# A second super's x moved earlier in head and queue, and layer-one sums and products in one PSUM bank, with four banks for D tiles

**Profiler page.** The page is one execution under the profiler, slowest core; times in us unless marked ns, Lnnn a source line. Parts: engine busy times, 40 slices in busy tenths (PEclk is TensorE's granted clock), DMA queues, the critical chain, the costliest instruction groups (busy, mean ns, idle before and its releaser), DMA issues.

```text
span 879.6 us, 15084 instructions
## 1 busy us (share of the span) xinstructions
PE 844.8 (96%) x3640; PEld 677.9 (77%) x3640; DVE 801.4 (91%) x2552; ACT 724.1 (82%) x2379; POOL 750.5 (85%) x692
## 2 busy tenths in 40 slices
PE   4879989999999999999999999999999999999998
PEld 3467868788787878878787887878788787878875
DVE  4369999999999999999999999999999999999965
ACT  3567978989898898988888898988898888888861
POOL 6577988989999898989999898999989899877861
PEclk9998999999999999999999999999999999999999
DMA  7782530706234170804417080531707053250000
GB/s 220 117 156 75 125 47 24 147 9 153 13 100 72 35 137 10 159 7 108 63 42 129 10 161 5 123 48 48 124 15 156 4 136 35 66 102 1 0 2 1
DMA packets 104827, 65.59 MB, mean 75 GB/s; under 512 B 79521, under 2 KB 90401, under 8 KB 100770
## 3 DMA queue, kind: packets, MB, share of 16 engines
q1 hardware_dynamic: 98530, 58.85, 34.1%
q0 software_dynamic: 4096, 2.11, 1.6%
q10 hardware_dynamic: 2112, 3.67, 1.2%
HBM read 59.43 MB, written 5.16 MB: 73 GB/s over the span
## 4 chain that ended last, share of the span: by engine, by line
PE 66%; DMA 9%; DVE 9%; SPq 7%; ACT 4%; issue 4%; POOL 0%; DVEq 0%; ACTq 0%
PE P L926 18%; PE P L929 18%; PE P L932 18%; DMA R<-x_dram 7%; DVE acc L803 5%; PE acc L919 3%; PE acc L920 3%; ACT t L608 3%; PE acc L921 3%; SPq L333 2%; SPq L361 1%; DMA x_dram<-x_sorted 1%; DVE z_lo L736 1%; SPq L348 1%; DVE zb L729 1%
## 5 line engine op out<-in xcount | busy, mean ns | idle before, releaser
L608 ACT ACTIVATE t<-P,xT 128x128 f32<-128x128 f32 x2048 | 585.3, 388 | 64.9 <-PE P L932 53.8
L453 POOL TENSOR_TENSOR t<-t 128x512 f32<-128x512 f32 x384 | 498.4, 1298 | 77.9 <-ACT t L608 65.5
L803 DVE SCALAR_TENSOR_TENSOR acc<-P,xT,acc 128x128 f32<-128x128 f32 x1664 | 467.4, 341 | 22.0 <-PE P L932 18.8
L926 PE MATMUL P<-w_hi,u_hi 128*128 128x512 f32 x1024 | 406.7, 397 | 4.0 <-DVE sums L813 3.2
L929 PE MATMUL P<-w_lo,u_hi 128*128 128x512 f32 x1024 | 400.8, 391 | 0.0
L932 PE MATMUL P<-w_hi,u_lo 128*128 128x512 f32 x1024 | 400.4, 391 | 0.0
L926 PEld LDWEIGHTS P<-w_hi,u_hi 128*128 128x128 f32 x1024 | 192.6, 188 | 54.0 <-ACT t L608 4.5
L932 PEld LDWEIGHTS P<-w_hi,u_lo 128*128 128x128 f32 x1024 | 192.7, 188 | 42.8 <-DVE u_lo L762 0.4
L929 PEld LDWEIGHTS P<-w_lo,u_hi 128*128 128x128 f32 x1024 | 192.8, 188 | 39.7 <-issue 1.0
L444 POOL DMA_INDIRECT gathered<-tables,rows x128 | 122.9, 960 | 21.3 <-issue 7.6
L574 ACT ACTIVATE z_hi<-zb 128x512 fp32r<-128x512 f32 x120 | 75.9, 632 | 37.4 <-DVE zb L729 37.4
(11 more groups left out here) (107 smaller groups left out, 379.6 us busy)
## 6 DMA issues: line engine op xcount, KB each, us to landing
R<-x_dram SPq DMA_DIRECT2D x60, 512.0 KB, 8.5
X<-x_dram SPq DMA_DIRECT2D x136, 64.0 KB, 2.2
X<-x_dram SPq DMA_DIRECT2D x60, 128.0 KB, 2.7
w_raw<-w ACTq DMA_DIRECT2D x8, 256.0 KB, 5.7
gathered<-tables,rows POOLq DMA_INDIRECT x128, 2.5
x_plain<-gathered SPq DMA_DIRECT2D x15, 128.0 KB, 1.7
x_dram<-x_sorted SPq DMA_DIRECT2D x30, 64.0 KB, 1.8
xT<-x_plain SPq DMA_DIRECT2D x15, 128.0 KB, 12.9
```

Source lines behind the costliest of these rows:

```text
L453: pool.tensor_tensor(total, total, t[:, s, k, :], ALU.add).then_inc(pool_step, 1)
L608: op = act.activation(t[:, b % 2, i, N * j:N * j + N], P[:, a % A_BANKS, N * j:N * j + N], ACT.Copy, scale=x_of(S, e, q, 4 * i + j))
L803: dve.scalar_tensor_tensor(product if step == CHAIN - 2 else at, product, x_of(S, e, q, 4 * HALF + step), before, ALU.mult, ALU.add).then_ ...
L926: pe.matmul(dst, hi, w1_hi[:, columns], start=True, stop=False)
```

**Timings so far.**

| what | value |
|---|---|
| time, median of 3 runs | 881.49 us (880.39 to 882.75) |
| the profiled execution's own time | 881.37 us |
| its span in the trace | 879.6 us |
| TensorE (PE) busy | 844.8 us, 96% |
| VectorE (DVE) busy | 801.4 us, 91% |
| GpSimd (POOL) busy | 750.5 us, 85% |
| ScalarE (ACT) busy | 724.1 us, 82% |
| mean granted TensorE clock | 0.996 of full speed |

**Computes.**

```python
e = stack([tbl_f[ids[:, f]] for f in range(32)], axis=1)       # [512, 32, 32]
def cin(x0, filters):                                          # filters: [1024, 128], [4096, 128]
    prev, outs = x0, []
    for W in filters:
        z = einsum('bhd,bmd->bhmd', x0, prev).reshape(b, h * m, d)
        prev = relu(einsum('bpd,pn->bnd', z, W[0]))
        outs.append(prev)
    return sum(concatenate(outs, axis=1), axis=-1)             # [512, 256]
h = concatenate([cin(e, (filter_0, filter_1)), dense_ctx], axis=1)
h = maximum(h @ W_top1 + b_top1, 0); h = maximum(h @ W_top2 + b_top2, 0)
y = h @ W_top3                                                 # [512, 1]
```

**Modification.** It changes seven things. `D_BANKS` goes from 3 to 4, and the bank for that comes from `zb`, which becomes another name of `acc1`: the products pass through the bank in which the layer-one sum is made afterwards. For that, the first product of a chunk waits until the last sum has been read (`u_ready`), and every layer-one matmul of a chunk waits for that chunk's fourth low part, where it waited for its own. The layer-one matmuls move from slots 7, 13, 15, 22, 23 to slots 19 to 23 (in the first chunk to 15, 17, 19, 21, 25), and some high and low parts and the sixteenth-row operations move by one to three slots. In the head, ScalarE sorts the x of super 1 ahead of `round_u(0)`, and SyncE's queue writes and reads that x ahead of the plain copy, and super 2's ahead of the indicator matrices and the tower's weights. The reading of the dense operands moves from chunk 3 to chunk 7.

```diff
--- before.py
+++ after.py
@@ -41,7 +41,7 @@
 PER = BLOCKS * HALF
 LAG = 6
 A_BANKS = 2
-D_BANKS = 3
+D_BANKS = 4
 ADDS = HALF
 CHAIN = 4 * HALF + 1
 SUM = 4 * HALF
@@ -58,19 +58,20 @@
 
 X_AT = 0
 Z1_AT = (1, 4, 10, 13)
-Z1_HI_AT = (3, 7, 11, 17)
-Z1_LO_AT = (3, 7, 11, 17)
-
-
-X16_AT = 20
-Z16_AT = (15, 22)
-ROUND_AT = (19, 27)
-Z16_LO_AT = (18, 28)
-L1_AT = (7, 13, 15, 22, 23)
+Z1_HI_AT = (3, 6, 10, 17)
+Z1_LO_AT = (3, 7, 11, 18)
+
+
+X16_AT = 18
+Z16_AT = (15, 20)
+ROUND_AT = (19, 24)
+Z16_LO_AT = (18, 26)
+L1_AT = (19, 20, 21, 22, 23)
+L1_FIRST_AT = (15, 17, 19, 21, 25)
 U_HI_AT = 23
 U_AT = 26
 U_LO_AT = 24
-S1_AT = {(0, 30): 0, (1, 14): 1}
+S1_AT = {(0, 28): 0, (1, 15): 1}
 
 
 SORT_AT = 5
@@ -209,7 +210,8 @@
         P = ps("P", [128, A_BANKS + D_BANKS, COLS])
         x_ps = ps("x_ps", [128, COLS])
         acc1 = ps("acc1", [128, COLS])
-        zb = ps("zb", [128, COLS]) if D_BANKS < 4 else None
+
+        zb = acc1
 
         ids_first = sem("ids_first")
         ids_in = sem("ids_in")
@@ -294,7 +296,7 @@
         TAIL1 = [P[:, 0, 0:LATE], P[:, 1, 0:LATE], x_ps[:, 0:LATE], acc1[:, 0:LATE]]
         TAIL_S2 = P[:, ENDS[0], 0:SB]
         TAIL2 = [P[:, ENDS[1], 0:LATE], P[:, ENDS[2], 0:LATE]]
-        TAIL3 = P[0:1, ENDS[3], 0:LATE] if D_BANKS == 4 else zb[0:1, 0:LATE]
+        TAIL3 = P[0:1, ENDS[3], 0:LATE]
 
         def loads(S):
 
@@ -395,25 +397,23 @@
                     .then_inc(r0_rest, 16)
             sp.wait_ge(z16_ready, 1)
             load_x16(sp, 0, x016_loaded[1])
-            load_xt0(1)
 
             def move(S):
-                write_plain(S)
                 sp.wait_ge(sorted_ready, S)
                 for e in range(2):
                     write_x(S, e, x_sorted[:, S % 2, e, :], x_written)
+                write_plain(S)
                 load_x(S)
                 load_xt(S)
 
-            move(1)
-            for dst, src in ((wt1[:, :, :], w_top1.rearrange("(k p) n -> p k n", p=128)),
-                             (wt2[:, :, :], w_top2.rearrange("(k p) n -> p k n", p=128)),
-                             (wt3[:, :], w_top3), (bt1[:, :], b_top1), (bt2[:, :], b_top2)):
-                sp.dma_start(dst, src).then_inc(tower_in, 16)
-            sp.dma_start(dense[:, :], dense_t).then_inc(dense_in, 16)
-            sp.dma_start(wt1_dense[:, :], w_top1_dense).then_inc(dense_in, 16)
-
-            sp.wait_ge(ind_set, 2)
+            sp.wait_ge(sorted_ready, 1)
+            for e in range(2):
+                write_x(1, e, x_sorted[:, 1, e, :], x_written)
+            load_xt0(1)
+            load_x(1)
+            write_plain(1)
+            load_xt(1)
+            move(2)
             sp.dma_start(ind_dram, ind[:, :, :].rearrange("p w s -> p (w s)")).then_inc(ind_written, 16)
             sp.wait_ge(ind_written, 16)
             row = 3 * SB
@@ -429,7 +429,15 @@
             sp.wait_ge(ind_written, 16 * 10)
             sp.dma_start(ind[:, :, :].rearrange("p w s -> p (w s)"), ind_dram).then_inc(ind_loaded, 16)
 
-            for S in range(2, SUPERS):
+            for dst, src in ((wt1[:, :, :], w_top1.rearrange("(k p) n -> p k n", p=128)),
+                             (wt2[:, :, :], w_top2.rearrange("(k p) n -> p k n", p=128)),
+                             (wt3[:, :], w_top3), (bt1[:, :], b_top1), (bt2[:, :], b_top2)):
+                sp.dma_start(dst, src).then_inc(tower_in, 16)
+            sp.dma_start(dense[:, :], dense_t).then_inc(dense_in, 16)
+            sp.dma_start(wt1_dense[:, :], w_top1_dense).then_inc(dense_in, 16)
+
+            sp.wait_ge(ind_set, 2)
+            for S in range(3, SUPERS):
                 move(S)
 
             sp.wait_ge(y_ready, 2)
@@ -652,6 +660,7 @@
             load_x0(act, (2, 3))
             copy_x(0)
             round_z16(0)
+            sort_x(1)
             round_u(0)
 
             for c in range(CHUNKS):
@@ -684,15 +693,15 @@
                             relu_u(m)
                     if e == 1 and n == (S2_AT if m < CHUNKS else S2_LAST_AT) and S > 0:
                         copy_s2(S - 1)
-                    if e == 0 and n == SORT_AT and S + 1 < SUPERS:
+                    if e == 0 and n == SORT_AT and 0 < S < SUPERS - 1:
                         sort_x(S + 1)
                     if c > 0 and n == POS_AT:
                         positive(c - 1)
-                    if c == 3 and n == 4:
+                    if c == 7 and n == 4:
 
                         act.wait_ge(dense_in, 32)
                         act.activation(dense_parts[:, :], dense[:, :], ACT.Copy).then_inc(dense_hi_ready, 1)
-                    if c == 3 and n == 7:
+                    if c == 7 and n == 7:
                         act.activation(wt1_dense_parts[:, :], wt1_dense[:, :], ACT.Copy).then_inc(dense_hi_ready, 1)
                         act.wait_ge(tower_in, 16 * 5)
 
@@ -717,7 +726,8 @@
                     dve.wait_ge(r0_loaded[k // 2], 64)
                 kind = z1_kind(m, k)
                 if kind == "V":
-
+                    if k == 0:
+                        dve.wait_ge(u_ready, m)
                     wait_count(dve, z1_lo_vec, z1_count(m, k, "VS") - 1)
                 elif m and z1_kind(m - 1, k) == "F":
                     dve.wait_ge(l1_step, 5 * (m - 1) + k + 1)
@@ -872,7 +882,7 @@
                             low_u(m)
                     if (e, n) in S1_AT:
                         sum_u(S, S1_AT[(e, n)])
-                    if c == 3 and n == 11:
+                    if c == 7 and n == 11:
                         dve.wait_ge(dense_hi_ready, 2)
                         dve.tensor_tensor(dense_parts[64:128, :], dense[64:128, :], dense_parts[64:128, :].bitcast(F32),
                                           ALU.subtract).then_inc(dense_lo_ready, 1)
@@ -913,7 +923,7 @@
                 if m == 2:
                     pe.wait_ge(w0_lo_ready, 1)
                 if kind in "VS":
-                    pe.wait_ge(z1_lo_vec, z1_count(m, k, "VS"))
+                    pe.wait_ge(z1_lo_vec, z1_count(m, 3, "VS"))
                 if kind == "P":
                     pe.wait_ge(z1_lo_pool, z1_count(m, k, "P"))
                 pe.matmul(acc1[:, :], w0_hi[:, k, :], z1_hi[:, k, :], start=(k == 0), stop=False)
@@ -1053,8 +1063,9 @@
                     if kind == "T":
                         tail_part(parts_now)
                         parts_now += 1
-                    if m < CHUNKS and n in L1_AT:
-                        layer1(m, L1_AT.index(n))
+                    steps = L1_AT if c else L1_FIRST_AT
+                    if m < CHUNKS and n in steps:
+                        layer1(m, steps.index(n))
                     if e == 1 and n == (CLOSE_AT if m < CHUNKS else CLOSE_LAST_AT) and S > 0:
                         if S == 1:
                             pe.wait_ge(ind_loaded, 16)
```

**Estimate beforehand.** TensorE was taken to set the time between 110 and 814 us, with VectorE close behind. The terms, 881.5 + 80 for the chunk pairs - 4 at the head, gave about 957 us; predicted 955, range 925 to 985.

**After the run.** New time over old: 1.1155, so slower.

| kernel | median, us | ratio to before, 95% interval |
|---|---|---|
| before | 880.94 | |
| changed | 981.51 (980.43 to 985.78, 6 runs) | 1.1155 (1.1132 to 1.1178) |

A forecast was written before the change was run, and what follows sets the result against it.

The forecast's parts named there:

- The length of a chunk up to the wait: From chunk start to VectorE's fourth low part, worked without a gap: 16.4 us in even chunks, 17.1 in odd ones.
- TensorE's arrival 13.7 us into the chunk: Behind slot 19, after 20 tiles or 60 matmuls at 0.229 us each, TensorE reaches the first layer-one matmul.
- the term 2 x 11.3: Behind the wait for the fourth low part, each of two chunks has 49 matmuls left, 11.3 us.
- the forecast had 5.5 more: Two chunks take 56.1 us instead of 50.6, 5.5 more; over 14.5 such pairs, 80 us.
- Four D banks make VectorE no faster: In the tile stream, four D banks let TensorE run ahead but don't speed up VectorE; no gain counted.
- The gain at the head of 4 us: Earlier x of super 1 removes idle time in 44 to 66 us: 4.8 us at most, 4 taken, early chunks included.

**Why the prediction was right in direction and range, and low in size.**

The prediction was 955 us in a range of 925 to 985, slower with a chance of 0.91. The changed kernel took 981.5 us against 880.9. The way was right and the time lies in the range; the loss was 100.6 us where 74 were forecast. A super has two chunks, called even and odd here; the places in the trace below are those of one such pair, from 440.99 to 499.27 us.

**The main cause, shown.** Layer-one sums and products share one bank, so no layer-one matmul may start until VectorE has made the fourth low part of the chunk. A kernel with separate banks and the sum in slots 19 to 23 took 904.9 us; with nothing added to it but the wait for the fourth low part it took 982.0. This one wait is worth 77.1 us, time waited and slower clock together. Moving the sum's matmuls from slots 7, 13, 15, 22, 23 to 19 to 23 costs another 31.1 us (873.8 to 904.9 us, separate banks). The head and the other moved slots give 7.4 us back. From 880.9: less 7.4, plus 31.1, plus 77.1, is 981.7 us. Each term is the difference of two kernels on one way from the old to the new, so another order of the steps could split the sum otherwise; the medians of the kernel before differ by up to 0.8 us between the comparisons. The 77.1 us are shown by one edit. How the bunched slots cost their 31.1 us is not: TensorE's waits for tile banks are 24.9 us with them and 3.7 without.

**The length of a chunk up to the wait: right.** The step was that VectorE can't begin a chunk's products before the first D tile and then works without a gap, so that the fourth low part ends 16.4 us into an even chunk and about 17.1 into an odd one. The changed trace has 16.26 and 17.21, and VectorE has no gap from its tiles at 442.55 us to the low part that ends at 457.25. The even chunk was to take 27.7 us (16.4 + 11.3) and took 27.76.

**TensorE's arrival 13.7 us into the chunk: too early, though it moved nothing.** The step was that TensorE has its 20 tiles done by then and waits for the low part. It waits in 30 chunks, 56.1 us in all, 1.5 and 2.1 us in the two chunks read. That is less than 16.3 - 13.7 = 2.6 and 17.2 - 13.7 = 3.5, mostly because an A tile ahead of it waits 0.7 to 1.1 us for its bank. As the trace reads, ScalarE stands meanwhile before a product that VectorE has yet to make (37.0 us of such waits of ScalarE, 28 times, from 110 to 900 us); this was not tested. The end of TensorE's wait is set by the low part, which ended where it was forecast.

**The clock: left out, and this is the step that missed.** The forecast took the 49 matmuls behind the wait at full pace in each chunk, 11.3 us, the term 2 x 11.3 of its sum. In the odd chunk TensorE stood idle 1.09 us, worked on four tiles, stood 2.12 us, and then the granted clock was 0.61 and 0.53 in two windows of 2 us, where it had been 1.00: the lower of its two levels, 1.2 GHz, for some 3 us. Matmul starts lay 0.43 us apart instead of 0.23, and the odd chunk took 30.5 us where 28.4 were forecast (17.1 + 11.3); 1.5 us of that is the clock. It fell so in 11 of 13 odd chunks behind 110 us with the same two idle stretches; in the two others it stayed up, and one that was measured from sum to sum took 28.70 us instead of about 30.25. The Trainium skill, in "TensorE: Matmul & The Clock Gate", section "Wait — 56ns, not 53.3ns?", gives 426.7 ns from start to start for 512 columns on the slow clock, which this trace bears out, and 215.7 ns on the fast one, where the starts in this trace lie about 230 ns apart. Six matmuls that nobody reads, put into the idle time of each chunk, brought the kernel from 981.5 to 965.9 us. The mean granted clock was 0.972 to 0.979 in the executions of the changed kernel and 0.993 to 0.996 in those with these matmuls. The terms of the forecast came to 957 us, 24.5 short, and by this comparison the clock is 15.6 of them. These matmuls left the even chunks as they were and took 1.5 us off the odd ones.

**The rest of the shortfall, about 9 us, is read and not tested.** With the idle time filled, two chunks took 56.74 us, 5.94 more than the 50.80 of the kernel before, where the forecast had 5.5 more: 0.44 us over 14.5 such pairs is about 6 us. The head gave 1.6 us alone and not 4, which is 2.4. In the kernel with the idle time filled, 13.5 us of waiting for the low part were left, and it was not taken apart further. A small part lies elsewhere: the chunk that carries the reading of the dense operands, now the eighth, stretched the distance between two sums to 35.7 us (224.43 to 260.14), 5.5 over the 30.24 of other odd chunks; before, it was the fourth, 29.27 us (107.70 to 136.97), 3.7 over the 25.6 of its like.

**Four D banks make VectorE no faster: right, as far as was run.** Separate banks with three D banks and the same wait took 982.0 us, shared bank and four D banks 981.5; the fourth bank alone was not run. TensorE's waits for D banks are 11.1 us with three and 2.6 with four, but its waits for A banks are 12.0 and 29.4, so it comes to the wait for the low part no earlier. The Trainium skill, in "Perfetto Trace Analysis", section "Optimization Strategy", says that a gap repeating on the engine that should be saturated can be a sign of too little room for the next tile. The repeating gap is in this trace, 30 times, but it comes from the order that the shared bank forces on the sum, and it is there with three D banks (53.5 us) as with four (56.1 us).

**The gain at the head of 4 us: right in sign, too high.** Alone, the head and queue part gives 1.6 us (878.75 against 880.39), ratio 0.9981 (0.9964 to 0.9999); in the two profiled executions it is 3.8 us (spans of 879.6 and 875.8), so the size is uncertain. In the changed kernel it is spent early: the last matmul of the sum for chunk 2 comes at 79.85 instead of 82.77 us, that for chunk 3 at 107.64 instead of 107.70.

**What to carry to other kernels.**

Where two engines are each over 95% busy, a new order between them has little room: VectorE had 7 us of 220 to spare, and one added wait per chunk cost 77 us. Before a bank is shared to win another one, find the last write of the first user and the earliest slot of the second, and lay both on the timeline; with this wait in the kernel, the bank that was won brought nothing. And when a wait is put into a dense stream of matmuls, reckon also with a slow clock behind it: here it cost 15.6 us of 981.5.

**What the runs showed of the hardware.**

- Idle stretches of 1.1 and 2.1 us, four tiles apart, were followed by the slow clock in 11 of 13 odd chunks and not in the two others; in the even chunks stretches of 0.7 and 1.5 us were not followed by it. In the kernel with separate banks and the added wait, the stretch ahead of the 2.1 us was only 0.4 us, and the slow clock came all the same. Filling 1.4 us of each chunk with unread matmuls kept the mean granted clock at 0.993 to 0.996 and made the kernel 15.6 us faster, though TensorE had 180 matmuls more to do.
- Products and low parts that pass through the bank of the sum take as long as in a bank of their own: 0.69 and 0.68 us for 128x512 in both kernels.
